# Loads and stores of a block-attention kernel: two DMA queues divided by column halves instead of by direction

## The edit

SyncE loads and stores the halves h = 0, ScalarE those with h = 1. Each engine issues its 8 opening loads at once. SyncE then goes through the units: it stores unit u and, once the store of unit u - 1 has landed, loads unit u + 7 in its place. ScalarE, in turn u of its loop, waits for the store of unit u - 4 and loads unit u + 4, and stores unit u - 1 where it did before. The parameters stay on SyncE's queue.

```diff
+    AHEAD = 4
...
             def load(u, h):
                 sp.dma_start(slot_part(u, h), dram_part(x, u, h)).then_inc(x_loaded[u % SLOTS][h], 16)
 
+            def store(u, h):
+                sp.dma_start(dram_part(out, u, h), slot_part(u, h)).then_inc(out_stored[u % SLOTS][h], 16)
+
...
             load(0, 0)
             sp.dma_start(par[:, first], params[:, first]).then_inc(w_loaded, 16)
-            load(0, 1)
             sp.dma_start(par[:, rest], params[:, rest]).then_inc(rest_loaded, 16)
             for u in range(1, SLOTS):
-                for h in range(HALVES):
-                    load(u, h)
-            for u in range(SLOTS, UNITS):
-                for h in range(HALVES):
-
-                    sp.wait_ge(out_stored[u % SLOTS][h], times(u - SLOTS))
-                    load(u, h)
+                load(u, 0)
+            for u in range(UNITS):
+                sp.wait_ge(out_kept, kept_before(u, 1))
+                store(u, 0)
+                if SLOTS <= u + SLOTS - 1 < UNITS:
+
+                    sp.wait_ge(out_stored[(u - 1) % SLOTS][0], times(u - 1))
+                    load(u + SLOTS - 1, 0)
...
         @block.scalar
         def _(act):
+            def load(u, h):
+                act.dma_start(slot_part(u, h), dram_part(x, u, h)).then_inc(x_loaded[u % SLOTS][h], 16)
+
+            for u in range(SLOTS):
+                load(u, 1)
             act.wait_ge(zero_made, 1)
...
                     keep(u + 1, 4, PARTS)
-                if u:
-                    store(u - 1, 0)
+                if SLOTS <= u + AHEAD < UNITS:
+
+                    act.wait_ge(out_stored[(u + AHEAD) % SLOTS][1], times(u + AHEAD - SLOTS))
+                    load(u + AHEAD, 1)
...
-            for h in range(HALVES):
-                store(UNITS - 1, h)
+            store(UNITS - 1, 1)
```

## What the kernel has to compute

```python
def _L0_conv_ref(x, w_ptg, b_ptg, w_out, b_out):       # x: 4 x 64 x 504 x 504, fp32
    y = jnp.einsum('oc,bchw->bohw', w_ptg, x) + b_ptg[None, :, None, None]     # 64 -> 3 * 16 channels
    # pad, unshuffle by LBS = 8, then by BS = 4: blocks of 16 tokens, OUT_CH = 16 * 8 * 8 = 1024
    ...
    qn = yb[:, :, :OUT_CH]
    qt = yb[:, :, OUT_CH:2 * OUT_CH]
    g = yb[:, :, 2 * OUT_CH:]
    sa = jax.nn.softmax(jnp.einsum('bik,bjk->bij', qn, qt), axis=2)
    o = jnp.einsum('bij,bjc->bic', sa, g)
    # shuffle back and crop
    ...
    out = jnp.einsum('oc,bchw->bohw', w_out, o) + b_out[None, :, None, None]
    return out + x
```

## The kernel as it stood

| | |
|---|---|
| median of 3 runs | 211.52 us (210.67 to 211.88) |
| the profiled execution | 210.38 us |
| its span on the slowest core | 208.8 us |
| spans of the 8 cores | 206.4 to 208.8 us |
| PE busy | 176.7 us (85%) |
| DVE busy | 138.5 us (66%) |
| ACT busy | 79.1 us (38%) |
| read and written | 33.25 and 33.03 MB, 317 GB/s over the span |

### One profiled run, no edit

One profiled execution on the slowest core, in us unless ns is written; L12 is line 12 of the kernel. 1 busy time (PEld: TensorE's weight loads), 2 busy tenths in 40 slices (PEclk: granted clock), 3 DMA queues, 4 the chain that ended last, 5 costly groups with the idle time before them and its releaser, 6 DMA issues.

```text
span 208.8 us, 5316 instructions; the slowest of 8 cores (206.4 to 208.8 us)
## 1 busy us (share of the span) xinstructions
PE 176.7 (85%) x2085; PEld 57.1 (27%) x2087; DVE 138.5 (66%) x240; ACT 79.1 (38%) x158; POOL 0.9 (0%) x9
## 2 busy tenths in 40 slices
PE   6397989689999999999999999999997989696100
PEld 1123232324242424242323233232323232332000
DVE  0004438569797979697969787887874877969800
ACT  2064544063535353535353434443344736210000
POOL 1000000000000000000000000000000000000000
PEclk9889999999999999999999999999999999999555
DMA  5999999999999999999999999999999999999991
GB/s 152 240 309 322 344 329 340 341 348 368 312 327 304 328 311 324 333 321 333 308 329 324 312 315 325 323 324 309 314 326 313 341 396 346 340 364 339 406 340 76
DMA packets 9527, 66.61 MB, mean 319 GB/s; under 512 B 1184, under 2 KB 1312, under 8 KB 5408
## 3 DMA queue, kind: packets, MB, share of 16 engines
q1 hardware_dynamic: 4896, 33.25, 55.7%
q10 hardware_dynamic: 4608, 33.03, 40.3%
HBM read 33.25 MB, written 33.03 MB: 317 GB/s over the span
## 4 chain that ended last, share of the span: by engine, by line
PE 42%; DMA 31%; DVE 13%; issue 4%; ACTq 3%; ACT 1%; DVEq 0%; SPq 0%
PE PS L338 26%; DMA out<-X 16%; DMA X<-x 12%; DVE X L294 9%; PE PS L385 6%; PE PS L369 5%; DMA par<-params 3%; ACTq L222 3%; PE PS L350 3%; DVE OF L282 2%; PE PS L356 1%; ACT QKG L205 1%; DVE GT L277 1%; DVEq L43 0%; ACT QKG L200 0%
## 5 line engine op out<-in xcount | busy, mean ns | idle before, releaser
L338 PE MATMUL PS<-X,par 128*32 128x512 f32 (+1 forms) x768 | 96.0, 602 | 6.4 <-DMA par<-params 3.4
L294 DVE SCALAR_TENSOR_TENSOR X<-PS,par,X 128x512 f32<-128x512 f32 (+1 forms) x128 | 85.3, 730 | 0.1
L205 ACT ACTIVATE QKG<-PS,par 128x512 f32<-128x512 f32 (+1 forms) x84 | 56.9, 680 | 72.8 <-PE PS L338 66.9
L385 PE MATMUL PS<-OF,par 32*128 32x512 f32 (+1 forms) x256 | 37.5, 640 | 4.6 <-DVE X L294 3.7
L277 DVE STREAM_TRANSPOSE GT<-QKG 128x1024 f32<-128x1024 f32 x16 | 19.9, 1245 | 30.2 <-ACT QKG L205 28.6
L338 PEld LDWEIGHTS PS<-X,par 128*32 128x32 f32 x768 | 19.3, 110 | 59.2 <-issue 57.4
L282 DVE STREAM_TRANSPOSE OF<-PS 128x1024 f32<-128x1024 f32 x16 | 20.0, 1249 | 5.0 <-PE PS L369 4.8
L350 PE MATMUL PS<-QKG 128*64 128x64 f32 x512 | 19.2, 225 | 3.9 <-issue 2.4
L350 PEld LDWEIGHTS PS<-QKG 128*64 128x64 f32 x512 | 16.7, 137 | 17.4 <-issue 17.4
L369 PE MATMUL PS<-GT,PT 32*32 32x256 f32 x512 | 21.4, 386 | 0.2
L385 PEld LDWEIGHTS PS<-OF,par 32*128 32x128 f32 x256 | 10.6, 182 | 14.4 <-issue 14.2
(11 more groups left out here) (13 smaller groups left out, 14.1 us busy)
## 6 DMA issues: line engine op xcount, KB each, us to landing
X<-x SPq DMA_DIRECT2D x16, 1024.0 KB, 24.0
out<-X ACTq DMA_DIRECT2D x16, 1024.0 KB, 24.3
X<-x SPq DMA_DIRECT2D x16, 992.0 KB, 24.4
out<-X ACTq DMA_DIRECT2D x16, 992.0 KB, 24.5
par<-params SPq DMA_DIRECT2D x1, 160.0 KB, 10.5
par<-params SPq DMA_DIRECT2D x1, 51.5 KB, 7.0
```

Of the source, the lines that this page charges most:

```text
L205: nc.scalar.activation(kept, made.rearrange("p (c t) -> p c t", c=PARTCOLS), ACT.Identity, bias=bias[:, kind:kind + 1]).then_inc(qkg_kept, 1)
L294: nc.vector.scalar_tensor_tensor(out=place, in0=made, scalar=bias[:, OUT_BIAS:OUT_BIAS + 1], in1=place, op0=ALU.add, op1=ALU.add).then_inc ...
L338: mm = nc.tensor.matmul(PS[quarter(r), proj_bank(u, j), 0:row_size(u)], W[:, kind, :], slot_rows(u, h, r, 1), start=True, stop=True)
L385: mm = nc.tensor.matmul(PS[:, out_bank(u, h) + q, 0:ROWS * PARTCOLS * size], WO[quarter(q), :], OF[quarter(q), g, :, PARTCOLS * h:PARTCOLS ...
```

## Measured

New time over old: 1.0334, so slower.

| | before | after |
|---|---|---|
| median | 211.59 us (4 runs, 210.67 to 211.88) | 220.17 us (4 runs, 217.0 to 220.74) |
| ratio, 95% interval | | 1.0334 (1.0271 to 1.0397): slower |
| last X load landed, median of the 8 cores (range) | 171.7 us (170.0 to 173.2) | 181.2 us (179.0 to 186.5) |
| first projection starts | 8.6 us (8.0 to 9.6) | 15.4 us (14.7 to 16.4) |
| last output addition ends | 197.4 us (195.9 to 201.3) | 208.6 us (205.0 to 214.5) |

The last four rows are worked out from the two traces, core by core. What follows rests on what the profiles of the experiments show as well.

What follows compares the result with a forecast made beforehand. The prediction took the DMA transfers to bound the kernel, with TensorE nearly full too. A gain of 1.2 us plus perhaps 0.3 us at the start gave 211.5 - 1.5 = 210.0 us, between 205.5 and 215.5.

Steps and rivals of the forecast that it cites:

- The transfers bound this kernel: Whole span: DMA engines busy all the time from 15 us on, 341 GB/s to 50 us, 323 between 50 and 100.
- the 24 us that were to hide a late start: Late in the span: the chain's 24.11 us on an X load issued at 144.09 us, to hide TensorE's 3 us later start.
- The late start: At the start: parameters share the rate with the second halves, so TensorE starts about 3 us later, hidden by the wait.
- The gain at the start: 4 to 8 us: a second queue lifts 240 GB/s to 341, 0.40 MB or 1.2 us, perhaps 0.3 us more before it.
- Only the order of the bytes changes, and the middle keeps its old rate: No byte or computation moves; first 50 us are loads alone, and the middle stays at its old 320 GB/s or so.
- neither queue would run dry: Both DMA queues: each should keep at least 2 MB in flight, so neither should run dry.
- The way to a slower kernel: ScalarE stands in eight load issues, then store waits; TensorE starves, last output some 10 us later, 216 us; slower by over 0.5%: 0.31.

## Review

### Why the prediction was wrong

The change made the kernel 3.3% slower (ratio 1.0334, 1.0271 to 1.0397), because X and the weights come late at the start, and X late again in the loop. The median core gets its last X half at 181.2 us instead of 171.7 and starts its first projection at 15.4 us instead of 8.6. What feeds TensorE now waits behind transfers that could have waited themselves. With the opening put back and the loop as changed the kernel took 1.021 of before, with the loop put back and the opening as changed 1.013. The prediction had put both at nothing.

**"The transfers bound this kernel", and the 24 us that were to hide a late start: this step failed.** The prediction read a piece of 24.11 us in the chain of waits as time in which TensorE stood still. It is the length of a transfer, from its issue to its landing. How long TensorE stood still for X is in the view of its waits, on the same core of the kernel before (us in total, times, longest us):

```profile
PE PS L338 <- DMA X<-x: 0.7, 1, 0.7
```

There was no 24 us reserve. What reserve there was stood at the end, as stores queued behind the last addition: 11.3 us on the slowest core, but on another core of the kernel before, whose span is 206.4 us, the last addition (its timeline on VectorE) leaves only 5.1:

```profile
193.44 7.82 DVE L294 SCALAR_TENSOR_TENSOR X<-PS,par,X 128x512 f32<-128x512 f32 x12
```

In the kernels that are bound by computation this tail is about 5 us (4.7 on the slowest core after the change, a median of 4.9 with the new opening alone). So computation already set the end of that core; the median core, with a tail of 10.6 us, had about 6 to give. The kernel stood on both limits: DMA engines full from 15 us on, TensorE at 49.19 of 50 us.

**The late start: right in kind, too small.** The prediction gave the parameters 3 us more; the first projection came 6.8 us later. With the new opening alone the kernel took 210.16 us against 207.39 before on that chip, 1.3% more. Issuing the parameters ahead of the first X load moved nothing (first projection at 15.3 us, ratio 1.033): the X load then arrived last. With all opening loads on one queue the first X load landed at 7.2 us, with a second queue beside it at 11.3 us (medians of the 8 cores), and the weights later still; TensorE did 0.02 us of work from 8 to 15 us on the slowest core. The Trainium skill, "DMA: Bandwidth & Descriptors", section "Issuing engines are not separate DMA queues", says that transfers from different issuing engines run on the same 16 engines and interleave. By that rule a second issuer brings no rate, and the trace agrees once the engines are full: 329 GB/s from 15 to 50 us, against 341 before. From 4 to 8 us, with small parameter rows under way, it did bring some, as follows.

**The gain at the start: two fifths of its size.** 4 to 8 us went from 240 to 279 GB/s. That is 4 us x 39 GB/s = 0.16 MB where 0.40 was forecast, and it bought nothing, as it was not what TensorE waited for.

**Only the order of the bytes changes, and the middle keeps its old rate: the rate was right, and the order, put at nothing, was the larger loss.** From 50 to 100 us 326 GB/s moved, against 323. That neither queue would run dry held on the slowest core only until about 175 us; from 190 to 210 us the DMA share was 0.51 to 0.53. What changed is which bytes came first. In the kernel before, SyncE had nothing but loads to issue, and each went out 0.1 us after its slot was free. The backlog lay in the stores, which nobody waits for until a slot is wanted again: when a core's last load landed, 19 of its 32 stores had landed before, 20 to 22 after the change.

Stores divided over both queues hold up the engine that issues them. With only the first halves' stores moved to SyncE, and every load on SyncE as before, the kernel took 1.8% more (213.97 us against 210.50). SyncE waits for one store to land before it comes to the next, so the stores went out 13.4 us after their output was ready (median) in place of 1.6 us, and the second halves' loads 20.7 us after their slot was free in place of 0.1 us. The last loads landed at 177.3 us, and TensorE waited 5.6 to 11.7 us for X on each core, where the kernel before waited at most 1.2. In the full change, where a load waits only for the store of its own half, SyncE's stores were held up less: 0.1 us in the median, at most 13.5. The same page of the Trainium skill, section "Queues, rings and completion order", says that each DMA engine takes turns between the queues that have work and works through each queue in order. By that rule a queue of stores alone leaves the loads their share; this fits the landing times, 13.0 us for a store on ScalarE's queue and 23.1 us for one on the queue with the loads, though no run here shows the turns themselves, nor what sharing a queue costs apart from SyncE's waits.

The prediction let every load wait only for its slot, and took no account of ScalarE issuing its loads late, in turn u for unit u + 4. After the change ScalarE's loads in the loop went out 9.5 us after their slot was free (median) and took 24.8 us to land, against 22.5 for the same halves before. Its very last load went out at 150.5 us, as before, but took 30.0 us in place of 20.9 (medians of the 8 cores). Given back to SyncE in the full change, these loads bring 1.1 points (1.033 to 1.022, on different chips for the change itself, on one chip for the variant with the parameters first). The lead has no slack left either: at 3 units ahead the kernel with the old opening went from 1.021 to 1.052 of before.

**The way to a slower kernel: the right victim, the wrong hand.** The prediction had ScalarE held up by issuing and by waits for stores, and 216 us. It also read 49.98 us as the time that SyncE needed to issue 15 opening loads. The fifteenth is the first load of the loop and waited for a store; up to 50 us the timeline of the kernel before has the 14 others alone, out in 24.17 us:

```profile
3.65 24.17 SPq L156 DMA_DIRECT2D X<-x  x14
```

ScalarE issued its eight loads in 4.22 us, before it had anything to do, and waited for a store once, 4.4 us, on one core. The 6.18 us issue of its first store, which had nothing ahead of it on ScalarE's own queue, went away as well. TensorE starved because the transfers landed late.

**What enlarges a wait.** TensorE's clock was at 1.2 GHz behind waits of about 3 us: with only the stores divided, it fell during a wait of 3.11 us, and the 16 projection matmuls behind it took 3.53 us, against 1.92 us for 16 slightly larger ones ahead of it. Each core starves at its own moments and the slowest of eight counts: spans from 206.4 to 208.8 us before, from 210.0 to 219.2 after. Four cores never waited for X in the changed kernel's loop, and their last additions still ended at 205.0 to 209.5 us, against 197.3 to 201.3 on the same cores before. The late start accounts for 6 to 7 us of that; on two of them another 3 to 5 us are open.

Open: how the loop's 2.1% divides between the divided stores and the shorter lead; the runs' intervals overlap. The parts also add up in one pair only: 1.3% and 2.1% against 3.3% for the whole, but 1.3% for the opening and 1.8% for the divided stores against 2.2% for the kernel that has both. Not tried: ScalarE's opening loads held back until the first X load and the weights have landed. Also open is what the pauses inside the score matmuls are, up to 4.2 us on one core, which the profile puts down to nothing; they stand in the kernel before too, up to 2.3 us.

### What to carry to other kernels

When DMA engines are full, the order of the bytes is the thing to tune: give what an engine will wait for a queue of its own, keep what can lag behind (stores) on another, let no issue stand in an engine's program behind a wait that it doesn't need, and don't fill a second queue at the start with loads that nobody needs yet. A long DMA piece in a chain of waits is a transfer's length; read the engine's own waits for the time lost. And before counting on slack, look at each core: the tail after the last computation on the core with the shortest tail is the slack that there is.

### What the runs showed of the hardware

- With eight 1 MB loads queued on each of two queues, TensorE could start its first projection, which needs the first megabyte and a small parameter transfer, at 14.2 to 17.0 us in every kernel with that opening; with the opening on one queue at 6.9 to 9.6 us.
- In an engine's program a DMA issue waits behind the waits ahead of it: stores on SyncE, between its waits for landings, went out 13.4 us (median) after their output was ready, where ScalarE had issued them after 1.6 us.
- The first store issue of ScalarE took 6.18 us while SyncE had its opening loads on its own queue (3.69 us with the loop divided and the opening left on SyncE); with half of the opening loads issued by ScalarE itself it took 0.35 us. Why is open.
- DMA engines at a busy share of 0.94 or more moved 298 to 357 GB/s in stretches of 40 us between 20 and 180 us, on every core of every kernel here, whichever queue held loads or stores.
